# The down projection by seven products, with its operands loaded from GpSimd's queue

**Profile.** One profiled execution on the slowest core, in us unless ns is written; L12 is line 12 of the kernel. 1 busy time (PEld: TensorE's weight loads), 2 busy tenths in 40 slices (PEclk: granted clock), 3 DMA queues, 4 the chain that ended last, 5 costly groups with the idle time before them and its releaser, 6 DMA issues.

```text
span 1683.4 us, 19289 instructions
## 1 busy us (share of the span) xinstructions
PE 1641.6 (98%) x7124; PEld 1337.6 (79%) x7124; DVE 1101.2 (65%) x1530; ACT 584.6 (35%) x956; POOL 96.2 (6%) x144
## 2 busy tenths in 40 slices
PE   6999999999999999999999999999999999999999
PEld 4778888888888888768777788888888888887687
DVE  7665555555576666887496555555556666668964
ACT  5543333333331111244355333333334211103432
POOL 4001000000000000000200000000000000000011
PEclk9999999999999999999999999999999999999999
DMA  5236222222342322223633252222233422233143
GB/s 192 77 99 234 87 85 91 85 85 85 109 150 89 98 88 88 85 97 127 148 69 102 93 189 85 85 85 91 92 103 118 135 88 88 88 90 117 50 139 75
DMA packets 63743, 175.83 MB, mean 104 GB/s; under 512 B 9090, under 2 KB 19586, under 8 KB 63650
## 3 DMA queue, kind: packets, MB, share of 16 engines
q1 hardware_dynamic: 49376, 133.33, 24.3%
q0 software_dynamic: 11968, 32.88, 7.1%
q10 hardware_dynamic: 2306, 8.39, 1.2%
HBM read 135.24 MB, written 42.21 MB: 105 GB/s over the span
## 4 chain that ended last, share of the span: by engine, by line
PE 83%; DVE 6%; issue 6%; ACT 2%; DMA 1%; SPq 1%; DVEq 0%; ACTq 0%; POOLq 0%
PE chain L663 30%; PE cd L663 11%; PE bc L663 11%; PE cd L777 7%; PE bc L777 7%; PE ex L777 7%; PE chain L777 6%; DVE xv_lo L1135 2%; DVE xr L1141 1%; DVE wv_lo L1135 1%; PE cd L677 1%; PE bc L677 1%; PE bc L743 1%; DVE xb L1138 1%; ACT xv_hi L819 1%
## 5 line engine op out<-in xcount | busy, mean ns | idle before, releaser
L663 PE MATMUL chain<-xv_hi,wv_hi 128*128 128x512 f32 x864 | 342.8, 397 | 29.3 <-ACT xb L819 17.1
L663 PE MATMUL chain<-xv_lo,wv_hi 128*128 128x512 f32 x864 | 340.0, 394 | 0.0
L663 PE MATMUL chain<-xv_hi,wv_lo 128*128 128x512 f32 x864 | 340.0, 394 | 0.0
L1135 DVE TENSOR_TENSOR wv_lo<-stage,wv_hi 128x512 fp32r<-128x512 f32 x216 | 148.2, 690 | 213.7 <-ACT wv_hi L819 213.6
L663 PEld LDWEIGHTS chain<-xv_hi,wv_hi 128*128 128x128 f32 x864 | 164.6, 191 | 69.5 <-ACT xb L819 20.0
L1135 DVE TENSOR_TENSOR wv_lo<-sums,wv_hi 128x512 fp32r<-128x512 f32 x162 | 112.0, 691 | 160.7 <-ACT wv_hi L819 160.5
L819 ACT ACTIVATE wv_hi<-stage 128x512 fp32r<-128x512 f32 x216 | 134.6, 628 | 205.6 <-PE cd L663 95.7
L819 ACT ACTIVATE xv_hi<-stage 128x1024 fp32r<-128x1024 f32 x88 | 88.9, 1051 | 328.1 <-PE cd L743 81.2
L663 PEld LDWEIGHTS chain<-xv_hi,wv_lo 128*128 128x128 f32 x864 | 164.3, 190 | 35.2
L663 PEld LDWEIGHTS chain<-xv_lo,wv_hi 128*128 128x128 f32 x864 | 164.7, 191 | 34.2
L819 ACT ACTIVATE xb<-chain 128x512 f32<-128x512 f32 x171 | 101.8, 595 | 236.3 <-PE chain L663 224.0
(11 more groups left out here) (163 smaller groups left out, 2559.6 us busy)
## 6 DMA issues: line engine op xcount, KB each, us to landing
stage<-w_gu SPq DMA_DIRECT2D x86, 512.0 KB, 4.6
stage<-w_down SPq DMA_DIRECT2D x44, 512.0 KB, 3.6
act_dram<-xb POOLq DMA_DIRECT2D x84, 256.0 KB, 2.3
stage<-act_dram SPq DMA_DIRECT2D x42, 512.0 KB, 3.6
xb<-lb_dram SPq DMA_DIRECT2D x132, 64.0 KB, 4.3
xr<-x_t SPq DMA_DIRECT2D x32, 256.0 KB, 6.4
xr<-x_t SPq DMA_DIRECT2D x16, 512.0 KB, 10.4
stage<-w_out SPq DMA_DIRECT2D x16, 512.0 KB, 4.4
```

The lines of the kernel that those rows point to most:

```text
L663: mm = nc.tensor.matmul(out_bank, wv[w][:, n % WRING, k * P:(k + 1) * P], x_operand(j, a, k), start=opens and first, stop=last, skip_group ...
L1135: return nc.vector.tensor_tensor(dst, whole, high.bitcast(F32), ALU.subtract)
```

**Starting point.**

- median of 3 runs: 1684.92 us (1684.72 to 1689.07)
- the profiled execution: 1685.17 us, span 1683.4 us
- TensorE matmul busy: 1641.6 us, 98%, 7124 matmuls
- VectorE busy: 1101.2 us, 65%
- ScalarE busy: 584.6 us, 35%
- granted TensorE clock, mean: 0.993
- DMA: 175.83 MB, mean 104 GB/s
- chain that ended last: TensorE 83%, VectorE 6%, issue 6%, ScalarE 2%

**Reference program.**

```python
def lora_add(base, inp, A, B):
    Ab = A[layer_idx][lora_indices]
    Bb = B[layer_idx][lora_indices]
    t = jnp.einsum('bri,bni->bnr', Ab, inp)
    return base + jnp.einsum('bor,bnr->bno', Bb, t) * SCALE
gate = lora_add(jnp.einsum('bnh,fh->bnf', x, W_gate), x, A_gate, B_gate)
up = lora_add(jnp.einsum('bnh,fh->bnf', x, W_up), x, A_up, B_up)
act = jax.nn.silu(gate) * up
down = lora_add(jnp.einsum('bnf,hf->bnh', act, W_down), act, A_down, B_down)
...
x = x + down
base = jnp.einsum('btd,od->bto', x, W)
...
x = x + base + SCALING * lora_out
```

**Patch.** The down projection also runs by seven products, over three groups of 4, 4 and 3 pairs of inner tiles and four pairs of output tiles in each group, 84 products in a half. The stages share one running list of products, so that weights are split four products ahead across stage borders. The four sums of activation blocks are made by VectorE in the gate stage, and seven variants of each pair of activation tiles are stored on GpSimd's queue. The same queue loads them back for each group, one 1 MB load for each of the seven, straight into the low-part tile, where they are split in place. SyncE's queue loads the weights of this stage, one load for each pair. The adapter's products use one bank; its up terms are added into four of the products of each pair in the last group. The output stage takes its first products in another order.

```diff
+GATE, DOWN, OUT = 0, 1, 2
+GROUPS = ((0, 4), (4, 4), (8, 3))
+LAST_GROUP = len(GROUPS) - 1
+DUO_PAIRS = KT // 2
+PAIRS = (FULL + 1, DUO_PAIRS * len(GROUPS), 1 + KT // 2)
+FIRST_LORA = (1, PAIRS[DOWN], 2)
 
...
+B_TERM = {22: 7, 12: 3, 11: 2, 21: 4}
+
+
+def down_schedule():
+
+
+    at = []
+    for g in range(len(GROUPS)):
+        for duo in range(2):
+            pairs = [DUO_PAIRS * g + 2 * duo + i for i in range(2)]
+
+            def both(*js):
+                return [("P", p, j) for j in js for p in pairs]
+
+            def ups(*of):
+                return [("B", p, which) for which in of for p in pairs]
+
+            def each(j, which):
+                return [e for p in pairs for e in (("P", p, j), ("B", p, which))]
+
+            if g < LAST_GROUP:
+                at += both(1, 2, 5, 6, 3, 7, 4) + ([("L", g, 0)] if duo == 0 else [])
+            elif duo == 0:
+                at += both(1, 5) + [("L", g, 0)] + both(6, 3, 7) + ups(22, 12) + both(2) + ups(11) + both(4) + ups(21)
+            else:
+                at += both(1, 5, 6) + each(3, 12) + each(7, 22) + each(2, 11) + each(4, 21)
+    return at
+
...
+V_STEPS = ({1: (-6, -5), 2: (-4, -3), 5: (-1, 0), 6: (1, 2), 3: (3, 4), 7: (5, 6), 4: (7, 8)},
+           {1: (18, 19), 2: (21, 22), 5: (24, 25), 6: (27, 28), 3: (30, 31), 7: (33, 34), 4: (36, 37)},
+           {1: (46,), 2: (49,), 5: (51,), 6: (53,), 3: (55,), 7: (57,), 4: (62,)})
+V_AT = {BEFORE[DOWN] + n: (g, j, i) for g, of in enumerate(V_STEPS) for j, ns in of.items() for i, n in enumerate(ns)}
...
+            def store_variant(half, i, j):
+
+                tail = i == FT // 2 - 1
+                if j == 1:
+                    pool.wait_ge(a_read, pair_no(half, GATE, 2 * i + 1) + 1)
+                elif j in (2, 3) and tail:
+                    pool.wait_ge(tail_done, half + 1)
+                    pool.wait_ge(stored[j], stored_no(half, i - 1))
+                elif j == 2:
+                    pool.wait_ge(a_read, pair_no(half, GATE, 2 * i + 2) + 1)
+                elif j == 3:
+                    pool.wait_ge(act1_done, (PAIRS[GATE] - 1) * half + 2 * i + 2)
                 else:
-                    pool.wait_ge(act1_done, (PAIRS[GATE] - 1) * half + p)
-                pool.dma_start(act_dram[half, p - 1, :, c * CH:(c + 1) * CH], buf(s, 0, c)
-                               ).then_inc(act_stored[s][c], 16)
+                    pool.wait_ge(t_made, made_no(half, i, j))
+                pool.dma_start(act_dram[half, i, REGION[j]], variant(j, i)).then_inc(stored[j], 16)
+
+            def load_v(half, g, j):
+
+                i, n = GROUPS[g]
+                if g == 0:
+                    pool.wait_ge(product_done, produced(half, GATE, PAIRS[GATE] - 1, j))
+                else:
+                    pool.wait_ge(product_done, produced(half, DOWN, DUO_PAIRS * g - 1, j))
+                pool.wait_ge(stored[j], stored_no(half, i + n - 1))
+                pool.dma_start(v_raw(j, slice(0, n)), act_dram[half, i:i + n, REGION[j]].rearrange("i p n -> p i n")
+                             ).then_inc(v_in[j], 16)
...
+                for i in range(FT // 2 - 1):
+                    for j in (1, 5, 2, 3, 7, 6, 4):
+                        if i == FT // 2 - 2 and j == 3:
+                            load_v(half, 0, 1)
+                            load_v(half, 0, 2)
+                        store_variant(half, i, j)
+                    if i == 1 and half == 0:
                         gather_lb(1)
+                for j in (5, 6, 3, 7, 4):
+                    load_v(half, 0, j)
+                for j in (1, 5, 2, 3, 7, 6, 4):
+                    store_variant(half, FT // 2 - 1, j)
+                for k, js in ((7, (7, 4)), (5, (5, 6)), (6, (2, 3))):
+                    for j in js:
+                        pool.wait_ge(stored[j], stored_no(half, FT // 2 - 1))
+                    pool.dma_start(xr[:, k, :], x_t[half, k]).then_inc(acc_in[k], 16)
+                for g in range(LAST_GROUP):
+                    for j in (1, 2, 5, 6, 3, 7, 4):
+                        load_v(half, g + 1, j)
...
+            def load_w(half, p):
+
+                i, n = GROUPS[group_of(p)]
+                m = p % DUO_PAIRS
+                for t in pair_tiles(DOWN, p):
+                    slot_free(sp, half, t)
+                sp.dma_start(down_raw(half, p), w_down[2 * i:2 * (i + n), :, 2 * P * m:2 * P * (m + 1)].rearrange("f p n -> p f n")
+                             ).then_inc(stage_in[tile_slot(half, T_DOWN + 2 * p)], 16)
...
+            def down_bank_free(half, p, j):
+
+                if j in (6, 7, 4, 3):
+                    pe.wait_ge(evicted, evicted_no(half, p, {6: 1, 7: 6, 4: 7, 3: 5}[j]))
+                elif p >= 2:
+                    pe.wait_ge(evicted, evicted_no(half, p - 2, {1: 4, 2: 2, 5: 3}[j]))
+                else:
+                    g = pair_no(half, GATE, PAIRS[GATE] - 1)
+                    pe.wait_ge({1: a_read, 2: c_read, 5: (b_read, d_read)[p]}[j], g + 1 if j == 5 else g + p)
+
+            def down_product(half, p, j):
+                n = step_no(half, DOWN, p, j)
+                down_bank_free(half, p, j)
+                pe.wait_ge(w_ready, n + 1)
+                if p % DUO_PAIRS == 0:
+                    pe.wait_ge(down_v_ready, v_no(half, group_of(p), j))
+                opens = j in (1, 2, 5)
+                steps = depth(DOWN, p)
+                for k in range(steps):
+                    for w, a in PASSES:
+                        mm = nc.tensor.matmul(bank_of(DOWN, p, j), wv[w][:, n % WRING, k * P:(k + 1) * P], x_operand(j, a, k),
+                                              start=opens and k == 0 and (w, a) == (HI, HI),
+                                              stop=k == steps - 1 and w == LO, skip_group_check=True)
+                mm.then_inc(product_done, 1)
+
+            def ldown_part(half, g):
+
+                pe.wait_ge(ad_ready, len(GROUPS) * half + g + 1)
+                for j in (1, 5, 2, 3):
+                    pe.wait_ge(down_v_ready, v_no(half, g, j))
+                if g:
+                    pe.wait_ge(evicted, evicted_no(half, "L", g - 1))
+                else:
+                    pe.wait_ge(tail_sum, CHUNKS * (half + 1))
+                steps = GROUPS[g][1]
+                for j in (1, 5, 2, 3):
+                    for k in range(steps):
+                        for a in (HI, LO):
+                            mm = nc.tensor.matmul(ex[:, 0, :], ad_tile(k, j), x_operand(j, a, k),
+                                                  start=(j, k, a) == (1, 0, HI), stop=(j, k, a) == (3, steps - 1, LO))
+                mm.then_inc(ldown_done, 1)
...
+            def up_term(half, p, which):
+
+
+                f, c = which // 10 - 1, which % 10 - 1
+                h = 2 * (p % DUO_PAIRS) + f
+                pe.wait_ge(ldown_split, 2 * (half + 1))
+                pe.wait_ge(b_down_ready, 2 * (half + 1))
+                bank = bank_of(DOWN, p, B_TERM[which])
+                if which == 21:
+                    pe.wait_ge(ldown_minus, half + 1)
+                    nc.tensor.matmul(bank, b_down_w(1, h), ranks[0:96, 3, :], start=False, stop=False, skip_group_check=True)
+                nc.tensor.matmul(bank, b_down_w(c, h), ranks[0:96, 2 * c, :], start=False, stop=True,
+                                 skip_group_check=True).then_inc(ups_done, 1)
+
...
+            def ahead(half, n):
+
+                if n + WRING < STEPS:
+                    round_w(half, *WAY[n + WRING])
+                if n in V_AT:
+                    round_v(half, *V_AT[n])
+
+            def round_v(half, g, j, i):
+                sc.wait_ge(v_in[j], 16 * (len(GROUPS) * half + g + 1))
+                ks = v_tiles(g, i)
+                copy(xv[HI][:, REGION[j], ks, :], v_raw(j, ks)).then_inc(down_v_hi, 1)
...
+            def make_t(half, i, j):
+
+                p = 2 * i + 2
+                tail = p == PAIRS[GATE]
+                b11, b12, b21, b22 = variant(1, i), buf(1, 0, 1), variant(2, i), variant(3, i)
+                if i:
+                    dve.wait_ge(stored[j], stored_no(half, i - 1))
+                if j == 5:
+                    dve.wait_ge(a_read, pair_no(half, GATE, p - 1) + 1)
+                    dve.wait_ge(act1_done, (PAIRS[GATE] - 1) * half + p - 1)
+                    one, other = b12, b11
+                elif j == 7:
+                    if tail:
+                        dve.wait_ge(tail_done, half + 1)
+                    else:
+                        dve.wait_ge(act1_done, (PAIRS[GATE] - 1) * half + p)
+                    one, other = b22, b12
+                elif j == 6:
+                    dve.wait_ge(t_made, made_no(half, i, 5))
+                    one, other = b22, variant(5, i)
                 else:
-                    rest(lo[0:TAIL], whole[0:TAIL], hi[0:TAIL]).then_inc(group_ready, 1)
+                    if not tail:
+                        dve.wait_ge(a_read, pair_no(half, GATE, p) + 1)
```

(168 more changed lines are left out.)

496 lines of the change are left out of this document (214 added, 282 removed).

**Effect.** The kernel needs nearly the same time, 0.48% more.

The changed kernel takes 1,693.62 us (median of 14 runs, 1,689.39 to 1,701.33) against 1,686.52 us of the kernel before in the same sessions (1,683.71 to 1,689.58): a ratio of 1.0048, with a 95% interval of 1.0034 to 1.0061. It is slower by half a per cent. The profiled execution took 1,691.38 us, its span 1,689.7 us.

The account below looks back on a forecast made before the run. The prediction took the down projection to be bound by TensorE, its matmuls filling 120.00 of 120.00 us. From 1,685 us it took 59 for fewer matmuls and added 14 for stalls: 1,640 us, range 1,622 to 1,668.

Parts of the forecast that it names:

- The count of matmuls: Down projection: 1,142 matmuls a half fall to 1,032 at 0.226 us each, 29 us less a half, 59 in all.
- full, not over: Down stage, VectorE per group of 28 products: 67 us of work against 76 of products and 7 of adapter matmuls.
- The activation loads: Down stage, software queue: 1 MB loads at about 275 GB/s, 4 us each against 5.4 us between two loads.
- The gate stage and its end: Gate stage: 40 subtractions on VectorE, perhaps 2 us a half; around the down stage's start, VectorE over, 5 us stall a half.
- The rival that was named: Down stage: activation loads of 10 us each hold products 4.6 us more, 42 times, 193 us back, about 1,830 us; slower 0.09.
- the chances: Whole kernel against the kernel before: 0.88 faster, 0.03 the same, 0.09 slower.

**Why the prediction was wrong.**

**The main cause.** The change saved its 50 us of TensorE and gave back 56. 31 us of that went in the down stages, where late weight loads met a VectorE with little to spare; the other 25 us went outside them, 10.7 of them ahead of the first. ScalarE stood idle for 64 us until down weights landed, where the kernel before had 2.4 us, and about 18 us of that it had room for its result and only the weights were missing; VectorE, whose instructions keep their order, stood behind it with evictions queued after the weight's split; and TensorE then waited for banks. With the weight loads cut to an eighth or a sixth of their size, so that most of the down weights are left out, and nothing else changed, the kernel took 1,671.5 us in place of 1,693.6 and each down stage 243 us in place of 253. With those loads small, VectorE's activation splits cut to a sixteenth, and the first activation loads sent ahead of a waiting store, it took 1,649.3 us against 1,686.2 for the kernel before, and each down stage 237 us.

**The count of matmuls, right, its price too high.** The prediction had 1,142 matmuls of the down projection in a half falling to 1,032. The trace has 7,124 and 6,904 in all. At 0.227 us that is 50 us; the prediction said 59, since it took the whole length of the old stage, 262.6 us, against a bare product of count and spacing for the new. 9 us of the error is there: 3.6 us in each half that the old stage lost at its end, and a rounded spacing.

**VectorE "full, not over", right as a sum and wrong as a conclusion.** It was busy for 193 us of 252 in a down stage, 76%. But a mean says nothing of order. The prediction priced VectorE's work and never asked what it waits for. From a wait of 4 us it needs a long stretch to catch up when only a quarter of its time is free, and evictions sit in the same queue. Cutting VectorE's activation splits alone to a sixteenth gave 1,668.5 us with the weights as late as before.

**The weight loads, missing from the prediction.** This is the step that failed first. It looked at the activation loads only. The staging ring holds two pairs of weights, and the new order works on two pairs at a time, so the tiles of a pair come free only when its last block is split. In the trace a load then went out 4.0 us before its first block could be rounded, in places that no wait had stretched. A load of 1 MB needs 5.5 us to land in the median, and none landed in under 4.4 us. With the activation loads alone cut to a quarter or a third, the weights still took 5.5 us and ScalarE still waited 52.5 us for them, so they are late without that traffic beside them. That sending them earlier would cure it follows from these times, but no run did it.

**The activation loads, mis-sized.** They were put at 4 us each from the share of time of the queue's packets; the kernel after has 7.5 us in the median for 1 MB. A queue's packet time is not the time to landing of one load. With these loads alone cut to a quarter or a third, the kernel took 1,675.4 us: 8.0 us came back in the down stages and 8.0 us ahead of them. So this term, which the prediction took to cost nothing, cost too. The Trainium skill, in "Trainium Kernel Development and Optimization", section Key Constraints, has it that loads issued from SyncE, ScalarE and GpSimd all run on the same 16 DMA engines and interleave. The traces agree: with weight loads of 128 KB beside them in place of 768 or 1,024 KB, the activation loads landed in 6.0 us.

**The gate stage and its end, priced at 2 us a half and 5 us.** The start of the first down stage slipped by 10.7 us, against the 7 priced. The first load of activations stood in GpSimd's queue behind a store that waited 12.13 us for VectorE. ScalarE then waited 5.2 us for that load with the gate's weights behind it, and TensorE 3.6 us. Sending the first two loads ahead of that store, with no work left out, gave 1,685.2 us, and a first down stage that starts 5.5 us earlier but runs 2.6 us longer.

**The clock, not priced at all.** TensorE's granted clock dropped during or just behind its waits. Windows from 469 to 480 us, first of the kernel before, which is then at the start of its down stage, then of the one after, which is still at the end of its gate stage (the clock is the first of the last three numbers):

```profile
469.00:480.00 11.00, 10.90 (x49) 8.98 (x49) 8.51 (x13) 6.01 (x10) 1.08 (x2) 1.00 0.77 268
```

```profile
469.00:480.00 11.00, 8.51 (x29) 6.54 (x30) 10.40 (x15) 4.76 (x7) 5.19 (x8) 0.84 0.78 259
```

Over the span the granted clock was 0.982 in place of 0.993. With two levels, 1.2 and 2.4 GHz, that is about 61 us at the lower one in place of 24. There, matmuls start 0.42 us apart in place of 0.23:

```profile
472.46 0.63 PE L884 MATMUL chain<-xv_hi,wv_hi 128*128 128x512 f32 x1
472.88 0.63 PE L884 MATMUL chain<-xv_lo,wv_hi 128*128 128x512 f32 x1
473.31 0.63 PE L884 MATMUL chain<-xv_hi,wv_lo 128*128 128x512 f32 x1
```

A part of these stretches is the waits themselves. In the kernel after 117 matmuls start in one, in the kernel before 46; 71 more, at 0.19 us more each, make an estimate of 14 of the 56 us: each wait is paid, and after some of them a run of slow matmuls too. The Trainium skill, in "TensorE: Matmul & The Clock Gate", section "What's actually happening", says that the gate gives full rate for activity and takes it back for idleness; that the drops here follow waits fits it.

**The rival that was named, and the chances.** The prediction's way to slower was activation loads of 10 us each that hold their products, to 1,830 us. The mechanism was near, operands late, but it was another load. It held products mostly not directly but through the order of VectorE's work, and it cost far less. A chance of 0.88 for faster rested on the sum of two engines' busy times alone.

**What stays open.** Every kernel that won back more than 10 us left out work, so no run shows how much a kernel that computes everything would keep. Outside the down stages even the one with small weight loads, small splits and earlier first loads is about 17 us longer than the kernel before. The trace names places: a wait of 4.1 us early in the gate stage, where VectorE has a clearing of 0.91 us and a first activation sum more in its queue, and a wait of 6.3 us early in the output stage, longer than before, where VectorE's sums and splits stand in another order. No run took these apart.

**What to carry to other kernels.**

A saving on the full engine is kept only if its feeders have slack in time, not only in the mean: for each load, set the moment when its buffer comes free plus the measured time to landing against the moment when its first reader wants it. Where evictions stand in one engine's order behind work that depends on a load, a late load takes the accumulation banks too, so either the load must be early or that engine must be light. In a queue that also carries stores, a load stands behind whatever the store ahead of it waits for.

**What the runs showed of the hardware.**

- A 1,024 KB load from GpSimd's queue landed in 7.5 us in the median beside 1,024 KB loads of weights and in 6.0 us beside 128 KB ones, and a 768 KB one in 4.9 us; 256 KB took 3.0 us, and 128 KB on SyncE's queue 2.4 us.
- The gains overlapped. By the ratios, small weight loads gave 1.4%, small activation splits 1.6% and the earlier loads 0.6%, 3.5% together if they added; the kernel with all three gave 2.7%.
- Waits of 1.9 to 6.3 us on TensorE were in places followed by stretches at the lower clock; the granted clock of the whole span moved by 0.011, and the 71 more matmuls in such stretches are worth an estimated 0.8% of the time.
